# Taking a head's key scan and the next head's sign counts in turn, and keeping x1 and the projected rows on chip, in a four-layer graph network

**Trace summary.** One profiled execution on the slowest core, in us unless ns is written; L12 is line 12 of the kernel. 1 busy time (PEld: TensorE's weight loads), 2 busy tenths in 40 slices (PEclk: granted clock), 3 DMA queues, 4 the chain that ended last, 5 costly groups with the idle time before them and its releaser, 6 DMA issues. The chain is left out here.

```text
span 3711.3 us, 54273 instructions
## 1 busy us (share of the span) xinstructions
PE 2429.8 (65%) x14721; PEld 1488.4 (40%) x14804; DVE 2179.2 (59%) x7011; ACT 1477.5 (40%) x2008; POOL 1866.7 (50%) x1914
## 2 busy tenths in 40 slices
PE   3988789953664455455445004888886587888767
PEld 1444445531342242143123002666664354444436
DVE  7999754683870591294089327787875543443433
ACT  4965596350129508805920001222211244444421
POOL 2000000000377577677767753777776277777760
PEclk9999889986769759957965556998997599999998
DMA  0100000378451252153133112212121222222211
GB/s 32 72 19 2 12 7 0 80 176 113 117 164 23 67 164 50 24 158 90 13 99 93 24 18 58 53 52 53 53 53 47 62 64 68 66 65 64 69 45 42
DMA packets 221292, 234.86 MB, mean 63 GB/s; under 512 B 139537, under 2 KB 183066, under 8 KB 221018
## 3 DMA queue, kind: packets, MB, share of 16 engines
q1 hardware_dynamic: 161694, 154.77, 14.9%
q0 software_dynamic: 58944, 77.06, 9.5%
q10 hardware_dynamic: 384, 0.00, 0.0%
HBM read 191.85 MB, written 39.85 MB: 62 GB/s over the span
## 5 line engine op out<-in xcount | busy, mean ns | idle before, releaser
L1317 POOL DMA_INDIRECT rows<-ranked_rows,where x800 | 770.1, 963 | 250.6 <-issue 238.6
L1756 POOL DMA_INDIRECT rows<-x,source x507 | 511.3, 1008 | 227.3 <-issue 218.6
L1966 POOL DMA_INDIRECT rows<-x,spot x435 | 420.7, 967 | 177.1 <-issue 128.6
L1547 PE MATMUL keys<-diagonal,marks 128*128 128x128 bf16 x2500 | 320.1, 305 | 252.6 <-DVE found_in L1408 230.9
L1872 PE MATMUL product<-whole,x_part 128*128 128x512 bf16 x1671 | 411.2, 389 | 88.1 <-DVE x_part L784 44.6
L1772 ACT CAST whole<-weighted 128x1600 bf16<-128x1600 uint16 x184 | 276.5, 1524 | 368.0 <-DVE weighted L1785 367.8
L1119 POOL MEMSET a_diag<- 128x8 f32 x1 | 0.1, 105 | 771.0 <-POOLq L115 771.0
L1408 DVE MAX8 found_in<-keys 128x8 f32<-128x768 f32 (+1 forms) x400 | 378.3, 988 | 11.0 <-PE keys L1547 6.0
L1547 PEld LDWEIGHTS keys<-diagonal,marks 128*128 128x128 bf16 x2500 | 231.0, 135 | 342.0 <-DVE found_in L1408 261.1
L965 PE MATMUL acc<-hop_parts,adj 128*128 128x384 bf16 x1875 | 314.3, 332 | 25.7 <-DVE hop_parts L784 25.7
L1521 PE MATMUL rank<-below,minus_half 128*128 128x512 bf16 (+1 forms) x504 | 187.3, 372 | 213.4 <-ACT squares L1569 213.2
(11 more groups left out here) (297 smaller groups left out, 4644.1 us busy)
## 6 DMA issues: line engine op xcount, KB each, us to landing
marks<-edge_marks SPq DMA_DIRECT2D x100, 800.0 KB
edge_marks<-adj SPq DMA_DIRECT2D x25, 800.0 KB, 5.4
rows<-ranked_rows,where POOLq DMA_INDIRECT x800, 2.4
type_codes<-code SPq DMA_DIRECT2D x23, 400.0 KB, 2.4
weighted<-type_codes SPq DMA_DIRECT2D x23, 400.0 KB, 3.2
rows<-x,source POOLq DMA_INDIRECT x507, 2.6
rows<-x,spot POOLq DMA_INDIRECT x435, 2.5
score<-neighbour_scores SPq DMA_DIRECT2D x4, 832.0 KB, 4.6
```

Of the source, the lines that this page charges most:

```text
L1317: pool.indirect_dma_start(rows[:, h % 2, t, k, :], None, att.ranked[h], bass.IndirectOffsetOnAxis(ap=where[:, h, t, k:k + 1], axis=0))\
L1547: ins = nc.tensor.matmul(keys[p % 2][:, (c - a) * P:(c - a + 1) * P], marks[:, n % RING, c, :], diagonal[:, h % 2, c, :].bitcast(BF16), st ...
L1756: pool.indirect_dma_start(rows[:, k % RING, c, :], None, x, bass.IndirectOffsetOnAxis(ap=cols["source"][:, n, c:c + 1], axis=0))\
L1966: pool.indirect_dma_start(rows[:, j, c, :], None, x, bass.IndirectOffsetOnAxis(ap=spot[:, j, c:c + 1], axis=0))\
```

**Timings so far.**

- median of 3 runs: 3717.75 us
- profiled execution, its own time: 3713.05 us
- its span: 3711.3 us
- TensorE matmul, busy: 2429.8 us (65%)
- VectorE, busy: 2179.2 us (59%)
- GpSimd, busy: 1866.7 us (50%)
- ScalarE, busy: 1477.5 us (40%)
- mean granted TensorE clock: 0.826 of full
- GpSimd gathers of the attention stage (L1317), 800 of 963 ns: busy 770.1 us, idle before 250.6 us
- DMA: 234.86 MB, mean 63 GB/s

**Reference program.**

```python
x = LN(x + hops(x))                 # 3 hops of D^-1/2 (A+I) D^-1/2, A[src, dst]
# attention, 4 heads of 32: h = x @ W ; edge (row=src, col=dst) and self loops
#   e = leaky_relu(a_i . h[row] + a_j . h[col], 0.2); per row and head the 8 edges
#   with the largest e stay; softmax over them; out = elu(sum alpha * h[col])
x = LN(x + attention(x))
# agg[dst] += (x[src] @ W_neigh) * edge_weight ; out = agg + x @ W_self + b
x = LN(x + weighted(x))
# per edge type r of 8: agg[dst] += x[src] @ W_rel[r] ; relu(x @ W_root.T + b + agg / deg)
x = LN(x + relational(x))
```

**Change tried.**

- The sign counts of head h+1 are taken in turn with the keys of head h: after each key tile two steps of counts, with VectorE's tie finding and combines rearranged to match. Head 0's first half is scattered before the second half's diagonal is made.
- A mark is made by two VectorE operations into a buffer of its own, from the first hop on (10 of 25 in the first two hops, 15 in the third), where ScalarE and VectorE made it together in the third hop before.
- x1 stays on chip between `propagate`, `project` and `rank_and_attend`, as do the projected rows; only the scores are stored. The weights of `project` are loaded during `propagate`.
- `by_type` is zeroed by ScalarE, a tile at a time inside the first `combine_layer`, no longer by GpSimd in one piece.
- The columns `low` and `key` are stored when first made and loaded again for the third layer.

```diff
-def group_keys(g, sel):
+def group_keys(g, sel, spare=None, kept=None):
 ...
+            for kind in kept or ():
+                sp.dma_start(kept[kind][:, :, :].rearrange("p g c -> p (g c)"), g.kept[kind]).then_inc(restored, 16)
+            if kept:
+                sp.wait_ge(restored, 16 * len(kept))
 ...
+            for kind, col in (("low", low), ("key", key)):
+                sp.dma_start(g.kept[kind], col[:, :, :].rearrange("p g c -> p (g c)")).then_inc(cols_out, 16)
 ...
+MARK = 0x3F7F
 ...
+MARKS_BESIDE = 1
+def propagate(g, adj, deg, in_deg, x, att, w, a, h1):
 ...
+    EARLY = (HOPS - 1) * (TILES // UN) * MARKS_BESIDE
 ...
-            sp.wait_ge(cleared, 2)
-            load_rows(sp, x, xin, again)
+            sp.dma_start(att.w[:, :], w).then_inc(w_loaded, 16)
             def store_marks(q):
                 sp.wait_ge(marked, q + 1)
                 sp.dma_start(g.marks[q * P:(q + 1) * P, :].rearrange("p (k c) -> p k c", c=P),
-                             adj[:, :, q * P:(q + 1) * P]).then_inc(marks_out, 16)
-            for q in range(TILES - 2):
+                             mark[:, :, :].bitcast(BF16)).then_inc(marks_out, 16)
+            for q in range(EARLY):
                 store_marks(q)
-            store_pieces(sp, x1, xin, res_ready, stored)
-            for q in range(TILES - 2, TILES):
+            sp.wait_ge(cleared, 2)
+            load_rows(sp, x, xin, again)
+            for q in range(EARLY, TILES):
                 store_marks(q)
-            sp.wait_ge(marks_out, 16 * TILES)
+            sp.wait_ge(w_loaded, 16)
+            sp.wait_ge(marks_out, 16 * TILES + 16)
 ...
-            for q in range(TILES):
-                act.wait_ge(summed, (HOPS - 1) * TILES + q + 1)
-                if q >= 2:
-                    act.wait_ge(marked, q - 1)
-                nc.scalar.activation(under[q % 2], adj[:, :, q * P:(q + 1) * P], ACT.Relu, scale=-1.0 / 256,
-                                     bias=topk[:, :]).then_inc(under_made, 1)
+            act.wait_ge(a_loaded, 16 * 2 * HEADS)
 ...
+            def make_mark(q, counts):
+                dve.wait_ge(marks_out, q * 16 + 16)
+                nc.vector.tensor_scalar(mark[:, :, :], counts, float(TOPK), -1.0, ALU.min, ALU.mult).then_inc(negated, 1)
+                dve.wait_ge(negated, q + 1)
+                nc.vector.tensor_scalar(mark[:, :, :], mark[:, :, :], MARK, None, ALU.bitwise_and).then_inc(marked, 1)
 ...
+                        if b < MARKS_BESIDE:
+                            q = i * MARKS_BESIDE + (hop * (TILES // UN) * MARKS_BESIDE + b)
+                            make_mark(q, adj[:, :, ds(q * P, P)])
 ...
-                if t >= 1:
-                    mark(t - 1)
+                if EARLY + t < TILES:
+                    make_mark(EARLY + t, adj[:, :, (EARLY + t) * P:(EARLY + t + 1) * P])
 ...
-            sp.dma_start(wt[:, :], w).then_inc(w_loaded, 16)
-            load_pieces(sp, x1, xt, loaded)
-            sp.wait_ge(h_sb, TILES)
-            for h in range(HEADS):
-                sp.dma_start(att.table[h].rearrange("(t p) c -> p t c", p=P),
-                             rows[:, :, h * ROW:(h + 1) * ROW]).then_inc(stored, 16)
-            sp.wait_ge(s_sb, TILES)
-            sp.dma_start(att.scores, s_row[:, :]).then_inc(stored, 16)
-            sp.wait_ge(stored, 16 * (1 + HEADS))
-        @block.gpsimd
-        def _(pool):
-            pool.memset(a_diag[:, :], 0.0).then_inc(cleared, 1)
+            for k, (lo, hi) in enumerate(((0, 13), (13, TILES))):
+                sp.wait_ge(s_sb, hi)
+                sp.dma_start(att.scores[:, lo * P:hi * P], s_row[:, lo * P:hi * P]).then_inc(stored, 16)
+            sp.wait_ge(stored, 32)
 ...
+    COMBINE_AFTER = [3, 11]
 ...
             def scatter(h, k):
                 pool.wait_ge(ranked, 2 * h + k + 1)
-                pool.wait_ge(rows_loaded[h % 2], 16 * (h // 2 + 1))
                 for t in range(*HALF[k]):
                     pool.indirect_dma_start(att.ranked[h],
                                             bass.IndirectOffsetOnAxis(ap=own_rank[:, t:t + 1], axis=0),
-                                            own_rows[:, h % 2, t, :], None).then_inc(scattered, 16)
-            for k in range(2):
-                diagonals(0, k)
+                                            att.rows[:, t, h * ROW:(h + 1) * ROW], None).then_inc(scattered, 16)
             for h in range(HEADS):
                 for k in range(2):
+                    if h == 0:
+                        diagonals(0, k)
                     scatter(h, k)
 ...
-            for t in range(TILES):
-                search(0, t)
-            for h in range(1, HEADS):
-                find_ties(h)
-                for q in range(3):
-                    combine(h - 1, q)
+            for h in range(HEADS):
+                if h >= 1:
+                    for q in range(3):
+                        combine(h - 1, q)
                 for t in range(TILES):
                     search(h, t)
-                    if t == 9:
-                        combine(h - 1, 3)
-                    if t == 17:
-                        combine(h - 1, 4)
+                    if h + 1 < HEADS:
+                        find_ties(h + 1, 2 * t)
+                        find_ties(h + 1, 2 * t + 1)
+                    if h >= 1 and t in COMBINE_AFTER:
+                        combine(h - 1, 3 + COMBINE_AFTER.index(t))
 ...
+                    make_keys(h, t)
+                    if h + 1 < HEADS:
+                        count_signed(h + 1, 2 * t)
+                        count_signed(h + 1, 2 * t + 1)
 ...
+                        if h >= 2 and (k * TILES + t) % 2 == 0 and (k * TILES + t) // 2 - 1 in COMBINE_AFTER:
+                            exponents(h - 2, 3 + COMBINE_AFTER.index((k * TILES + t) // 2 - 1))
 ...
             for k in range(2):
                 take_codes(0, k)
-            take_ranks(0)
+                take_ranks(0, [k])
             for h in range(1, HEADS):
                 take_signs(h)
                 for q in range(3):
                     exponents(h - 1, q)
                 take_ranks(h)
 ...
-        @block.gpsimd
-        def _(pool):
-            for t in clear:
-                pool.memset(t, 0.0).then_inc(zeroed, 1)
-            if clear:
-                pool.wait_ge(zeroed, len(clear))
 ...
+                    if clear is not None:
+                        part_of = clear[:, :, t * P:(t + 1) * P]
+                        if t == 0:
+                            act.wait_ge(vec, 1)
+                        nc.scalar.copy(part_of, zero[:, :].unsqueeze(2).broadcast_to(part_of.shape)).then_inc(zeroed, 1)
 ...
+            def weigh_at_once():
+                group_keys(g, {kind: cols[kind] for kind in ("place", "weight", "source", "typed")},
+                           kept={kind: cols[kind] for kind in ("low", "key")})
+                mixed_sum(g, cols, x2, weighted)
+            in_windows(g, weigh, weigh_at_once)
```

More of the change, by code:

```diff
@@ L97, in __init__ @@
         self.marks = nc.dram_tensor("edge_marks", [NP, NP], BF16, kind="Internal").ap()
+        self.kept = {kind: nc.dram_tensor(f"kept_{kind}", [P, PADDED * CHUNKS], F32, kind="Internal").ap()
+                     for kind in ("low", "key")}
         self.tile_ends = sb("tile_ends", [1, 3, TILES // 3], I32)
@@ L277, in group_keys @@
         place = g.sbuf(ctx, "place", [P, GT, GE], F32)
[L278 to L284, removed]
+        made = [kind for kind in sel if kind not in ("place", "weight")]
+        for n, kind in enumerate(made + ["bad"]):
+            if spare is None:
+                val[kind] = g.sbuf(ctx, kind + "_val", [P, GT, GE], F32)[:, :, :]
+            else:
+                val[kind] = spare[:, n * GT * GE:(n + 1) * GT * GE].rearrange("p (t e) -> p t e", e=GE)
+        bad = val["bad"]
+        if "power" in sel:
+            exponent = val["power"].bitcast(I32)
         val["place"] = place
@@ L894, in propagate @@
     PW = PARTS * D
+    EARLY = (HOPS - 1) * (TILES // UN) * MARKS_BESIDE
     with g.phase() as ctx:
-        h = [g.sbuf(ctx, "hop_parts", [P, TILES, PW], BF16) for _ in range(2)]
-        xin = h[1][:, :, :].rearrange("p t d -> p (t d)").bitcast(F32)[:, 0:TILES * D].rearrange(
-            "p (t d) -> p t d", d=D)
+        h = [g.sbuf(ctx, "hop_parts", [P, TILES, PW], BF16), h1]
+        xin = rows_within(h1)
         s1 = g.sbuf(ctx, "scale", [P, TILES], F32)
@@ L904, in propagate @@
         rest = g.sbuf(ctx, "rest", [P, D], F32)
[L905 to L910, removed]
+        unused = g.sbuf(ctx, "unused", [P, NP], U8)
+        mark = g.sbuf(ctx, "mark", [P, TILES, P], I16)
+        negated, marked, marks_out = (g.sem(ctx, n) for n in ("negated", "marked", "marks_out"))
         excess = g.sbuf(ctx, "excess", [P, TILES], F32)
@@ L921, in propagate, with _ @@
         parts_ready, summed, drained = g.sem(ctx, "parts_ready"), g.sem(ctx, "summed"), g.sem(ctx, "drained")
```

(132 more changed lines are left out.)

83 lines of the change are left out of this document (25 added, 58 removed).

**Estimate beforehand.** GpSimd's gathers were taken to pace attention, with other stages bound differently. Terms 60+16+22+8+28+17+8 = 159 us, less 10 for reappearing waits, gave 3718-149 = 3569 us, range 3530 to 3620.

**Effect.** Faster: a run takes 4.1% less time than it did.

The changed kernel took 3562.05 us (median of 4 runs, 3556.00 to 3564.91) against 3713.99 us before (median of 4): a ratio of 0.9586, 95% interval 0.957 to 0.9601, 151.9 us less. The profiled execution of the changed kernel is the quickest of its four (3556.00 us), so the stages add up to some 5 us more than the medians show.

A forecast was written before the change was run, and what follows sets the result against it.

The forecast's parts named there:

- The turns: Attention stage: sign counts in turn with keys finish codes earlier, so GpSimd's waits at heads 1 to 3 go; -60 us.
- Gathers as the pace: Attention stage: GpSimd's 800 gathers, about 1.25 us each, set the pace; a tile's eight take 10 us.
- The feared case: Attention: interleaved turn at half clock passes 17 us, keys pace the stage; 200 us over the sum, near 3765 us; slower 0.03.
- The clock: Attention turns: a clock that stays low would make the 60 us gain smaller; half clock is part of the slower case.
- Head 0's early scatters: Before the first gather: half of head 0's scatters move under the compare phase, 13 x 1.26 = -16 us.
- Marks: End of the hops: marks taken early save 15 us of lag between TensorE's end at 797.5 and the norm at 814.0.
- The tail and the weights: After the closing norm: no closing store saves 7 to 8 us of tail; weights already on chip, -8 us.
- Head rows not stored: Projection to attention: stores of head rows held attention until 903.2; with scores alone stored, -28 us.
- The combine layer: First combine layer: without GpSimd's memset beside VectorE's 18.8 us copy, -17 us net of new ScalarE copies.
- the columns that are no longer made: Fewer columns made: -8 us.
- waits that reappear: Whole kernel: 10 us taken off the summed gain of 159 us for waits coming back elsewhere.

**Why the prediction was right, and which step missed.**

The forecast was 3569 us (3530 to 3620) and a gain of 149 us; the kernel took 3562.05 us, 151.9 us under the 3713.99 us of before. The main cause was named: GpSimd's gathers pace the attention stage, and it stood idle for codes of heads 1 to 3 because their sign counts began only after a whole head's keys. Taken in turn, the counts finish while GpSimd still gathers. One step missed, that of the marks.

- **The turns, forecast -60 us.** Right in kind and in size. GpSimd's waits for the codes of heads 1 to 3 fell from 62.7 us to nothing, and from the first gather to the last the stage is 62.6 us shorter. With the order of keys and counts put back alone, the kernel took 3640.59 us, 78.5 us more: over half of the gain. That is the main cause of the measured outcome.
- **Gathers as the pace.** With seven gathers for each tile in place of eight (100 fewer) the kernel took 3435.95 us, 126.1 us less, and waited for codes no longer than with eight (44.1 us in both). From VectorE's first key scan of a head to its last, the 25 turns took 180 us at head 0 (929.3 to 1109.2) and 195 and 196 us at heads 1 and 2, so 7.2 to 7.8 us a turn, under the 10 us of a tile's eight gathers. The feared case, turns of more than 17 us at a cost of 200 us, did not come, but its sum does not hold: keys pace the stage once a turn passes some 10 us, and 75 turns of 17 us would have cost some 500 us (an estimate, 75 x 7). The room that was left is 2 to 3 us a turn. The clock, named as a risk, was granted at 0.98 of full from 950 to 1100 us and at 0.82 from 1175 to 1430 us.
- **Head 0's early scatters, forecast -16 us.** The stretch from the start of attention to the first gather is 15.5 us shorter, and with the scatters late again the first gather came 14.3 us later and the kernel took 3575.46 us. But this term and the one above are not independent, which the sum did not see. From the start of attention to the last gather the kernel before took 1302.9 us, with the turns alone it is 1240.2 (scatters late), with the early scatters alone 1302.5 (keys and counts in the old order), and with both 1224.8. So the turns alone give 62.7 us, the early scatters give 15.3 on top of them, and without them 0.4: the early start is then lost again as a longer wait at head 1 (35.4 us where it was 21.5). The 78.5 us of the order contain what the scatters give, and the costs of the two reversals may not be added.
- **Marks, forecast -15 us: the step that missed.** The prediction said that marks taken early would let the closing norm begin with the end of TensorE's hops at 797.5 us in place of 814.0. It began at 815.9. The prediction gave the 15 marks of the third hop no term, and overlooked that the new code has one buffer for them: fourteen wait until the store of the last has landed, 31.0 us in all, a tile takes 6.15 us, and TensorE, which ran freely before, waits 16.6 us. So the hops themselves end at 814.5 us, and the lag went from behind TensorE's last matmul to in front of it. With a second buffer for the third hop alone the kernel took 3543.04 us, the hop ran at 4.1 us a tile and the norm began at 797.6. VectorE had the room; the buffer did not.
- **The tail and the weights, forecast -7 to -8 and -8 us.** Together 18.75 us, from the start of the norm to the first projection of x. No store of x1 is waited for, weights are on chip, and x is no longer loaded from memory for the projection; none of the three was tried by itself.
- **Head rows not stored, forecast -28 us.** From the first projection of x to the start of attention 34.7 us were gained. With the four stores of head rows put back, and nobody reading them, attention began 32.2 us later, 1.6 us of it from in front of that stretch, and the kernel took 3592.58 us. The size was a little low. The loop of the kernel before did end at 864.3 us, as estimated, 38.9 us ahead of attention; the forecast left 11 us of this standing, and in the changed kernel 3.4 us are left (848.1 to 851.5).
- **The combine layer, forecast -17 us.** From the load of x for the third layer to the end 19.8 us were gained; with the memset back on GpSimd the kernel took 3580.65 us, 18.6 us more: while it runs, VectorE's copy of the self weights, for which TensorE waits, takes 18.6 us in place of 0.2. From the last gather to the load of x for the third layer 7.5 us were gained, forecast 8 for the columns that are no longer made; that was not tried by itself.

The terms came to 159 us, 10 us were taken off for waits that reappear, and the forecast gain was 149 us; measured were 151.9 us by the medians and 157.0 by the two spans. That closeness is partly luck. By the stages, the norm began 1.85 us later where 15 us were to be gained, 17 us short, and this was made good by some 7 us more in the projection and some 3 us more each in the tail, the gathers and the combine layer. The 10 us taken off then happened to meet a gain that is 5 us smaller by the medians than by the spans. A wait did appear, 16.6 us of TensorE in the third hop, but none at the codes of heads 1 to 3.

**What to carry to other kernels.**

When one engine issues back to back and stands idle only at hand-overs, price a reordering by those idle stretches alone, and prove the pace by taking some of that engine's work away: here 100 gathers fewer gave 126 us. A head start of the pacing engine is a gain only if nothing else holds that engine up later (here the early scatters gave 15 us with the turns and 0.4 us without), so test a pair together as well as singly. When work moves into a buffer of its own, count its time until the buffer is free again, store included, not only the instructions that fill it.

**What the runs showed of the hardware.**

VectorE's copy of 128x128 f32 from SBUF to SBUF took 18.8 us while GpSimd's memset of 128x25600 ran (21.4 us), 0.23 us with the memset gone, and 18.6 us with it back. It was not slowed in proportion but held until the memset was over: with the memset back, the memset ended at 2731.78 us and the copy at 2731.86. Not every VectorE instruction is held so: a memset of 128x1 on VectorE took its 0.06 us while GpSimd's was running. The Trainium skill, page "SBUF — State Buffer", section "SBUF: two separate sides", says that GpSimd and a VectorE instruction in a mode that uses two ports, which an f32 copy from SBUF to SBUF triggers, share a port pair; whichever starts first holds it for its whole instruction, and the other blocks. The three traces agree.

TensorE's granted clock was higher where keys and counts were mixed than where keys ran alone. Each line below is a stretch: its length, the busy us of TensorE's matmuls, its weight loads, VectorE, ScalarE and GpSimd (with the number of instructions), the granted clock as a share of full (2.4 GHz), the DMA share, and GB/s. In the kernel before, keys with scans and then counts:

```profile
1290.00:1400.00 110.00, 67.07 (x522) 48.30 (x521) 104.78 (x192) 6.80 (x6) 82.69 (x85) 0.54 0.57 170
1400.00:1550.00 150.00, 76.83 (x367) 32.40 (x375) 8.81 (x27) 141.52 (x105) 106.99 (x115) 0.96 0.14 24
```

and of the changed kernel, keys in turn with counts, and the last head's keys alone:

```profile
950.00:1100.00 150.00, 101.56 (x864) 58.72 (x862) 94.67 (x166) 132.87 (x99) 113.44 (x121) 0.98 0.45 129
1750.00:1850.00 100.00, 59.74 (x469) 43.06 (x469) 95.19 (x176) 1.20 (x7) 74.82 (x78) 0.52 0.55 163
```

Keys alone ran near half clock (0.54 and 0.52, the 1.2 GHz level) in both kernels, counts alone near full (0.96), and the mixture near full (0.98) in this stretch, though at 0.82 on average from 1175 to 1430 us. A key matmul took 220 ns in the mixture against 306 ns alone. GpSimd paced the stage, so a faster TensorE as such gained nothing there; whether the turns would still have stayed under 10 us at half clock, no run shows.

The two operations that make a mark cover the same 3200 elements but took 1.82 us (bf16 counts, a slice of 25 pieces, to int16) and 0.99 us (int16 in place). The prediction had not told them apart; which of type and layout makes the difference was not tried.
